# Routing in a fused FFT convolution and expert layer: the rank product moved behind the transforms, the places behind the layer output, the region offset moved to VectorE, and the splits of the weights moved

## The edit

- `rank` no longer adds the region's first row; `place` sums the rank into a float tile and one more VectorE instruction adds 4224 times the expert's number.
- On TensorE `rank` comes behind both halves of `fwd` and no longer between them. On VectorE, in all steps before the last full one, `place` comes behind the layer output and its mean and no longer ahead of them.
- The low part of expert 3 is taken in step 5, that of expert 4 in step 8 where expert 3 was, that of expert 5 behind the tables, with 6 and 7; so two splits leave the end of step 8.
- The splits behind the tables wait until GpSimd has issued the last scatter, and no longer until the scatters of rows 6 and 7 have landed.

```diff
--- before.py
+++ after.py
@@ -909,8 +909,9 @@
                 if not row.first(2):
                     dve.wait_ge(sem(f"scattered{buf(row.b - 2)}"), sent(row.b - 2))
                 V.tensor_copy(zn[buf(row.b)][:, :, H + 1], mif[:, 1])
-                with nc.allow_low_precision(reason="one term of each sum is not zero, and it is a whole number"):
-                    V.tensor_reduce(pos[row.par][:, :, :], prod[:, :, :, :], AX.X, ALU.add).then_inc(sem("pos_ready"), 1)
+                do(V.tensor_reduce(posr[:, :, :], prod[:, :, :, :], AX.X, ALU.add))
+                V.scalar_tensor_tensor(pos[row.par][:, :, :], mif[:, :, :], float(REGION), posr[:, :, :], ALU.mult,
+                                       ALU.add).then_inc(sem("pos_ready"), 1)
 
             def step(n):
                 nxt, cur, tail, last_tail = (Row(n, k) for k in (1, -1, -2, -LAG))
@@ -938,7 +939,7 @@
                         choose(last_tail)
                 if nxt.live:
                     mult(nxt, 0)
-                if last_tail.live and n <= B:
+                if n == B:
                     place(last_tail)
                 if cur.live:
 
@@ -950,10 +951,12 @@
                     last.then_inc(sem("o_ready"), 1)
                     dve.wait_ge(sem("o_ready"), cur.b + 1)
                     V.tensor_scalar(mv[1][:, :, 0], st[:, 1, 0, 0:4], -1.0 / H, None, ALU.mult).then_inc(sem("o_mean"), 1)
+                if last_tail.live and n < B:
+                    place(last_tail)
                 if nxt.live:
                     mult(nxt, 1)
                 if n == B:
-                    split_low(3)
+                    split_low(4)
                 if cur.live:
                     do(inverse(cur, 1))
                     V.tensor_tensor(xb[:, cur.b], mv[1][:, :, 0], rs[:, 1, 0:4], ALU.mult).then_inc(sem("st_o"), 1)
@@ -970,8 +973,6 @@
                     choose(tail)
                     scales_x1(cur)
                     place(tail)
-                    split_low(4)
-                    split_low(5)
                 if n == B + 1:
                     choose(tail)
                     place(tail)
@@ -1040,9 +1041,9 @@
             dve.wait_ge(sem("rsm_ready"), 1)
 
 
-            for b in (6, 7):
-                dve.wait_ge(sem(f"scattered{buf(b)}"), sent(b))
-            for e in (6, 7):
+
+            dve.wait_ge(sem("rows_sent"), 1)
+            for e in (5, 6, 7):
                 split_low(e)
             dve.wait_ge(sem("in_b"), 32 * E)
 
@@ -1188,6 +1189,7 @@
                     scatter(tail, 0, 8)
                 elif n == B + 1:
                     scatter(tail, 0, 8)
+                    pool.sem_inc(sem("rows_sent"), 1)
                 for b in FOLDS.get(n, ()):
                     fold(b)
 
@@ -1325,9 +1327,7 @@
                 pe.wait_ge(sem("mask_ready"), row.b + 1)
                 to = route(row.b)[1][:, 64:96]
                 m = mask[:, :, :].rearrange("p t e -> p (t e)")
-                TE.matmul(to.rearrange("p (t e) -> p t e", t=4), ident[:, :],
-                          iota8[:, 1].unsqueeze(1).to_broadcast([P, 4, E]), start=True, stop=False)
-                TE.matmul(to, upper[:, 0, :], m, start=False, stop=False)
+                TE.matmul(to, upper[:, 0, :], m, start=True, stop=False)
                 for q in range(1, 4):
                     TE.matmul(to[:, q * E:4 * E], upper[:, 1, :], m[:, 0:(4 - q) * E], start=False, stop=False)
                 if not row.first():
@@ -1352,10 +1352,9 @@
                 nxt, cur, tail, last_tail = (Row(n, k) for k in (1, 0, -2, -LAG))
                 if nxt.live and nxt.b:
                     fwd(nxt, 0)
+                    fwd(nxt, 1)
                 if last_tail.live and n <= B:
                     rank(last_tail)
-                if nxt.live and nxt.b:
-                    fwd(nxt, 1)
                 if cur.live:
                     inverse(cur, 0)
                 if n == B:
@@ -1469,7 +1468,7 @@
 
 
 HIGH = {0: (0, 1), 1: (2,), 4: (3,), 7: (4,), 8: (5,)}
-LOW = {1: (0, 1), 2: (2,)}
+LOW = {1: (0, 1), 2: (2,), 5: (3,)}
 SPREADS = ((0, 2), (2, 4), (4, 8))
 FOLDS = {-1: (4, 5), 0: (6, 7)}
 USES = ("st_x", "st_o", "st_r", "st_x1")
```

## The computation

```python
x = x + layernorm(attn(layernorm(x)))    # attn: y = irfft(rfft(x)*rfft(K)); layernorm(x + y + x*D)
x = x + layernorm(ffn(layernorm(x)))
# ffn, for x of 8 x 512 tokens x 256:
z = layernorm(x, g, b)
probs = softmax(z @ rW + rb)             # 8 experts
topv, topi = top_k(probs, 2)
w = mask / max(sum(mask), 1e-8)          # mask holds the two topv of a token
hid = gelu(einsum('bth,ehf->btef', z, W1) + b1)
outs = einsum('btef,efh->bteh', hid, W2) + b2
ffn = x + sum(outs * w)
```

## Where the time went without the edit

| | before |
|---|---|
| median of 3 runs | 599.28 us |
| lowest, highest | 598.61, 601.99 us |
| profiled execution: its time, its span | 601.33, 599.5 us |
| TensorE matmul busy in the span | 502.3 us (84%) |
| VectorE busy | 461.9 us (77%) |
| ScalarE busy | 346.5 us (58%) |
| GpSimd busy | 226.8 us (38%) |
| granted TensorE clock, mean | 0.948 |

### Profiler output for the unedited kernel

How to read it: one execution, slowest core, us unless ns; L and a number is a source line. 1 busy time by engine, 2 the same in 40 slices (tenths; PEclk the granted TensorE clock), 3 DMA queues, 4 the chain that set the end, 5 groups by cost and what they waited for, 6 DMA issues and landing times. The chain is left out here.

```text
span 599.5 us, 12592 instructions
## 1 busy us (share of the span) xinstructions
PE 502.3 (84%) x2903; PEld 420.9 (70%) x2904; DVE 461.9 (77%) x1412; ACT 346.5 (58%) x751; POOL 226.8 (38%) x195
## 2 busy tenths in 40 slices
PE   0388899878999787697999999999999999947760
PEld 0138888767888774445888889888988988936640
DVE  6999886999888867746777777777777877823885
ACT  6992845475676587613555555555555555560584
POOL 0000568643778775750222223223322233342310
PEclk9997999999999977898999999999999999977985
DMA  6205800100121779554322222222222222219933
GB/s 183 100 1 206 282 5 1 59 13 9 63 73 53 263 253 367 181 157 151 101 85 70 70 70 79 78 72 70 72 76 80 70 70 70 70 40 380 328 130 140
DMA packets 37261, 69.59 MB, mean 116 GB/s; under 512 B 7568, under 2 KB 23696, under 8 KB 36720
## 3 DMA queue, kind: packets, MB, share of 16 engines
q1 hardware_dynamic: 30752, 51.48, 26.1%
q0 software_dynamic: 6480, 17.77, 8.4%
HBM read 42.02 MB, written 27.21 MB: 115 GB/s over the span
## 5 line engine op out<-in xcount | busy, mean ns | idle before, releaser
L1205 POOL DMA_INDIRECT y_rows<-y_sb,dst x71 | 76.7, 1080 | 193.5 <-DVE y_sb L1087 140.1
L1407 PE MATMUL psum<-ws,z_hl 128*128 x426 | 118.7, 414 | 1.5 <-DVE z_hl L1064 1.5
L1426 PE MATMUL psum<-ws,h_hl 128*128 x852 | 116.0, 285 | 0.1
L1426 PEld LDWEIGHTS psum<-ws,h_hl 128*128 128x128 f32 x852 | 103.6, 189 | 0.3 <-issue 0.3
L1407 PEld LDWEIGHTS psum<-ws,z_hl 128*128 128x128 f32 x426 | 76.1, 191 | 16.3 <-issue 2.1
L614 ACT CAST h_hl<-psum 128x512 fp32r<-128x512 f32 x71 | 41.7, 587 | 73.4 <-PE psum L1416 73.4
L1165 POOL DMA_INDIRECT z_rows<-zn,pos x64 | 68.9, 1076 | 23.6 <-issue 17.1
L1072 DVE TENSOR_TENSOR hb<-psum,b1r 128x512 f32<-128x512 f32 x71 | 49.1, 692 | 36.3 <-issue 34.7
L606 ACT ACTIVATE z_f<-psum,gb 128x128 f32<-128x128 f32 x142 | 57.0, 451 | 19.4 <-PE psum L1394 17.1
L620 ACT ACTIVATE hg<-hb 128x512 f32<-128x512 f32 x71 | 44.9, 632 | 34.7 <-DVE hb L1072 34.7
L1301 PE MATMUL psum<-yf,it 128*128 128x256 f32 x256 | 60.0, 390 | 2.6 <-DVE r L922 2.6
(11 more groups left out here) (207 smaller groups left out, 880.4 us busy)
## 6 DMA issues: line engine op xcount, KB each, us to landing
z_in<-z_rows SPq DMA_DIRECT2D x71, 129.0 KB, 2.1
w_raw<-in_dram SPq DMA_DIRECT2D x16, 512.0 KB, 4.8
ya<-y_rows SPq DMA_DIRECT2D x16, 512.0 KB, 6.0
xs<-in_dram SPq DMA_DIRECT2D x8, 512.0 KB, 5.5
x_dram<-xs SPq DMA_DIRECT2D x8, 512.0 KB, 8.0
out_dram<-acc SPq DMA_DIRECT2D x8, 512.0 KB, 2.6
b1r<-in_dram SPq DMA_DIRECT2D x8, 256.0 KB, 7.4
x1m<-x_dram SPq DMA_DIRECT2D x4, 512.0 KB, 4.3
```

The lines of the kernel that those rows point to most:

```text
L1205: pool.indirect_dma_start(y_rows, bass.IndirectOffsetOnAxis(ap=dst[q][:, 0:1], axis=0), y_sb[q][:, :], None).then_inc(sem(f"y_out{q}"), 16)
L1407: last = TE.matmul(ps_h[q], z_hl[q][:, a, k], w_at(e1, c, k * F, F), start=n == 0, stop=n == 5)
L1426: last = TE.matmul(ps_y[q], h_hl[q][:, a, k], w_at(e2, c, 1024 + k * H, H), start=n == 0, stop=n == 11)
```

## A guess before measuring

TensorE was taken to pace the row pipeline's steps and GpSimd's chain of scatters to set the tile loop's start. Gains of 3 - 0.7 + 3.4 + 0.7 = 6.4 us gave 593.0 us, range 588.5 to 598.0.

## On the chip

Slower: a run takes 1.4% more time than it did.

The change made the kernel slower: 608.41 us (median of 10 runs, 606.15 to 610.88) against 599.98 us (10 runs, 598.43 to 602.25), a ratio of 1.0136 with a 95% interval of 1.0113 to 1.0158. The profiled execution took 607.53 us, its span is 605.7 us; the profiled execution of the kernel before took 601.33 us, its span is 599.5 us. So the two traces differ by 6.2 us, and 2.2 of the 8.4 us between the medians lie outside them.

What follows compares the result with a forecast made beforehand.

Steps and rivals of the forecast that it cites:

- The later place now releases the turn almost as late as TensorE gets there.: Row pipeline steps: with VectorE's little slack, this cut the counted gain from 4.5 us to 3 us.
- The hole ahead of the rank and the offset product, 1.1 us in each of four steps.: TensorE in the row pipeline: filling its 0.71 us mask wait and dropping 0.41 us of offset product saves 4.5 us.
- The split put into step 5, 0.7 us.: VectorE in step 5: the split lasts 2.24 us against a slack of 1.63 us, a loss of 0.7 us.
- Row 7's scatters end 3.4 us sooner behind its places.: End of row pipeline: without two splits delaying row 6's scatters, GpSimd's chain ends at 262.8 and not 266.2.
- the 0.7 us that I had counted: Start of tile loop: first gather arrives sooner and VectorE is free by then, a further gain of 0.7 us.
- The loop itself only shifts.: Loop over tiles: it starts sooner, with no gain or loss of its own in the sum.
- The other side.: Whole kernel: late place holds the turn each step, three splits cost VectorE 2.24 us each; 602.5 us, slower given 0.05.

## Looking back

### Why the prediction was wrong

**The main cause.** I forecast 593 us and a gain; the kernel went from 599.98 to 608.41 us. Steps 3 to 6 of the row pipeline, forecast to shrink by 2.3 us with the split in step 5, grew by 7.5 us in the trace. The change put the place of a row (the VectorE instructions that form the row numbers of the tokens' copies) directly behind the instruction that also releases GpSimd's combine. TensorE's next turn (the transposes that open the routing of the next row) has to wait for the place. The place and the combine ran side by side, and two of the place's instructions, the addition that carries the counts on and a copy, took 1.02 and 1.00 us where they take 0.17 us alone; both ended with the GpSimd instruction beside them. In step 6 the place lasted 2.80 us, its result came 13.4 us into the step, and TensorE was ready for the turn at 10.6 us; the waits of four steps sum to 10.0 us. With nothing changed but that GpSimd's combine waits for the place, the place took 1.12 us, the waits 2.3 us together, and the kernel 599.95 us, a ratio to the kernel before of 0.9989 (0.9970 to 1.0008): the whole loss of 8.4 us is gone. With the place put back ahead of the layer output it took 601.06 us (1.0017).

The Trainium skill's page "SBUF — State Buffer", section "Who interferes with whom", states that a VectorE instruction with two SBUF inputs, or a copy in a two-port mode, and a GpSimd instruction that reads SBUF exclude each other for their whole length. The trace agrees: the addition (two SBUF inputs) and the copy ended with the GpSimd additions of 1.26 us beside them, while the product of the place between them, whose second input lies in PSUM, kept its 0.27 us. In which mode the copy ran the trace doesn't show.

**"The later place now releases the turn almost as late as TensorE gets there."** This step failed: the place released the turn 1.7 to 3.6 us after TensorE got there. I summed the durations of the place from the trace of before, where it never ran beside a combine (0.17 us for the held instructions), and so put the places about at TensorE's arrival. 1.7 us of collision per step were missing. Without the collision (GpSimd's combine held until the place was done) the waits were 0.27 to 0.42 us in three of the steps and 1.34 us in the one behind the split, and steps 3 to 6 together gained 1.7 us, the split included, where I had 2.3 us.

**The hole ahead of the rank and the offset product, 1.1 us in each of four steps.** They went, and that made the wait larger: in steps 4 and 5 TensorE was ready for the turn 11.9 us into the step and not 12.9, and the place was not. In step 6 it was ready at 10.6 us, as the split in step 5 had held VectorE, by whose first instruction the step is counted. For step 3 the 0.71 us read in step 6 didn't hold: there the kernel before waits 2.72 us for the mask, so TensorE was now ready 3.0 us sooner (9.9 us into the step), and the wait at the turn was the longest, 3.64 us. The line of before:

```profile
138.71 0.41 PE L1328 MATMUL psum<-iota,ident 128*128 128x32 f32 x2 [2.72 <-DVE mask L898]
```

With the late place alone and the rank left between the transforms TensorE waited 0.3 us at the turn, the steps took 18.5 us and the kernel 602.76 us (1.0049). The moves cost more together than one by one.

**The clock.** I had no term for it. In the profiled execution of the change the granted clock fell to 0.50, the lower level of 1.2 GHz, behind the longest two waits at the turn: 1.1 us after the wait of 3.64 us, and at the end of that of 2.93 us. There the second half of the inverse took 5.31 and 4.29 us where it takes 3.62 at full clock: 2.4 us, and 0.9 us more on the turn of step 6. Stretches of the kernel after, in step 3 and in step 6 (the granted clock is the third figure from the end of a line):

```profile
148.00:150.00 2.00, 2.00 (x6) 1.56 (x6) 1.97 (x8) 1.45 (x2) 1.39 (x3) 0.50 0.19 66
206.00:208.00 2.00, 1.74 (x9) 1.77 (x10) 2.00 (x5) 0.00 (x0) 1.31 (x2) 0.50 1.01 412
```

Behind the waits of 1.74 and 1.67 us it stayed at 1.00. The Trainium skill's page "TensorE: Matmul & The Clock Gate", section "HAM oscillation — how this bites in real kernels", states that a TensorE that waits between bursts of products can be throttled again, so that the next burst starts at the low clock. The trace agrees for the wait of 2.93 us; behind that of 3.64 us the turn itself still ran at full clock, in 1.06 us.

The length of the wait doesn't settle it. In the kernel with TensorE's number of instructions made up again, whose row pipeline is the same, the clock fell behind a wait of 1.97 us in step 3 (20.40 us) and stayed at 1.00 behind one of 2.94 us in step 6, which took 18.72 us and not 20.22. With expert 3's split out of step 5, step 3 had its low clock ahead of the turn and took 18.73 us and not 20.39. So of the 7.5 us in steps 3 to 6 some 3.1 hang on where the low clock fell in this execution; some 3.0 are four steps of 18.75 us in place of 18.0, which the held turn gives at full clock behind it, and 1.3 are the split.

**The split put into step 5, 0.7 us.** Under-sized (by its own rows, 2.24 - 1.63, it was 0.6). With it moved behind the tables the kernel took 605.04 us (1.0078) where the change took 608.41 (1.0136). It delays VectorE by 1.3 us in step 5, and TensorE, then further ahead, waits longer at the next turn (2.93 us and not 1.67); in the execution profiled it also lost clock there, 1.5 us in step 6. With the collision gone the step with the split took 18.7 us against 17.1 to 17.5 of its neighbours.

**Row 7's scatters end 3.4 us sooner behind its places.** The mechanism was right, the size was off: from the places to the end of the last scatter it took 12.38 us, 1.1 us less than before (13.49). The backlog went, and row 7's first scatter came 0.5 us after its places where it had come 3.05 us after them. But 1.4 us were lost on the last scatter, which took 2.36 us and not 0.96, as the three splits began 0.8 us ahead of it, although they were to wait until it had been issued: the semaphore came before the trace has it begin. From the end of the last scatter to the first expert product the 0.7 us that I had counted came.

**"The loop itself only shifts."** Wrong by 2.4 us in the profile (247.2 to 249.7). All six kernels with the offset on VectorE show 249.3 to 250.2 us, the two without it 247.2 and 247.1. With the offset moved alone the kernel took 602.55 us (1.0042), though its first expert product came sooner. Restoring TensorE's number of instructions didn't help (249.5 us). What in the moved offset slows code that it doesn't touch, by 0.2 us in each of 11 turns, stays open; VectorE's stream, which has eight instructions more ahead of the loop, wasn't tried by itself.

**The other side.** The strongest way to a slower kernel that I gave, 602.5 us, named the late place and the splits, but held neither the collision nor the clock nor the loop; so it ended 6 us short. It was not added up either: its three splits at 2.24 us are 6.7 us, which with 599.3 us make 606.0 us before anything is put down for the late place or taken off for the gains.

### What to carry to other kernels

When an instruction is moved on VectorE, look at what GpSimd does at the new place: what is released by the same semaphore runs beside it, and durations read at the old place don't hold. Two moves that each shift a few tenths of a microsecond can open one wait together; count the arrival at the next meeting point on both engines, not the saving on each. Where the clock falls behind a wait, that comes on top: the same step took 20.4 us with half clock behind the turn and 18.7 us with full clock there. A single trace doesn't tell how often it falls there, so compare several before it is priced.

### What the runs showed of the hardware

- A VectorE addition of 128 x 8 bf16 elements and a copy of 128 x 4 took 1.02 and 1.00 us beside GpSimd additions of 1.26 us, and 0.17 us away from them. It goes both ways: in the kernel after a GpSimd addition that met the split in step 5 took 3.24 us, against 1.27 alone. It ended 1.14 us after the split did, which is close to its own length:

```profile
190.52 2.28 DVE L873 TENSOR_TENSOR ws<-w_raw,ws 128x2048 fp32r<-128x2048 f32 x1
190.70 3.24 POOL L1151 TENSOR_TENSOR yf<-yf,tmp 128x512 f32<-128x512 f32 x1 [0.68 <-DVE mv L969]
```

- An increment of a semaphore that stands behind an indirect DMA in GpSimd's program let VectorE go on by 268.59 us, while the trace (whose spans on GpSimd are rough) has that DMA begin at 269.35 us. In all five kernels with this increment VectorE went on some 0.8 us ahead of the last DMA.
- Waits of 1.97 and 2.93 us at the turn were followed by half clock (granted 0.50), and one of 2.94 us at the same place in another execution was not (granted 1.00).
- A loop that no edit touched ran 0.9 to 1.2% slower (249.3 to 250.2 us against 247.2) in every kernel in which eight small instructions had been added to VectorE and eight products taken out of TensorE ahead of it, or TensorE's number been made up again by others.
